# An earlier load for the last group of rows, and another order for the last two expert outputs

## The chip, the cores and the metric

The kernel runs on one core of a Trainium2 chip. The time is that of the whole program on the device, in microseconds (us). Times within the program are counted from its first instruction in one execution that the hardware profiler took; its span is the time from the first to the last instruction. TensorE (PE) does the matrix products, VectorE (DVE) and ScalarE (ACT) the work on elements, GpSimd (POOL) starts the indirect DMAs, and SyncE (SP) starts the plain ones.

## The reference

There are 6250 nodes with 256 float32 features each and 100,000 edges. The first half is a graph layer that needs only the in-degree of each node: four features of the degree, widened to 256, go through two linear layers with a ReLU between, and are added to x. The second half is a mixture of eight experts with two experts per node.

```python
x = x + h_gnn @ W2 + b2                       # the graph layer, h_gnn = relu(feats(degree) @ W1 + b1)
xn = layernorm(x) * gamma + beta
top_vals, top_idx = top_k(xn @ Wr + br, 2)
w = softmax(top_vals)
y = sum over the two experts e of  w[e] * (gelu(xn @ W1[e] + b1[e]) @ W2[e] + b2[e])
out = x + y
```

## The kernel before

**First part (to about 75 us).** The degrees are counted with one-hot products, and the degree features are written to DRAM, from where they are loaded back as columns.

**Graph layer and routing (about 85 to 205 us).** The nodes are cut into 49 tiles of 128, in seven groups of seven tiles. The x rows of a group lie in one of five ring buffers, `ring[g % 5]`, so groups 5 and 6 use the buffers of groups 0 and 1 again. For each tile, TensorE makes the hidden layer (L1166) and its product with W2 (L1175, L1177), VectorE adds that to the x rows in the ring (L968) and takes the statistics (L970). After a group's last tile, VectorE works out the norm; ScalarE normalizes (L614), TensorE transposes and makes the router's logits (L1186, L1195), and VectorE picks the two experts of each node and the row of the buffer `routed` to which it goes. GpSimd then scatters each tile of the ring twice, once for each of its two experts, with 14 indirect DMAs in a group (L518). The semaphore `sent[g % 5]` counts these.

SP's program is one list. In its loop over the groups (from L378) it stores the group's x rows to `out` in two parts (L384), loads features (`load_features`), loads two experts' W1 (`load_w1`, L375), and for groups 5 and 6 loads x rows (`load_x`, L346) once the scatters of the ring's former user have landed (L391). In this version group 6's rows are loaded in the round of group 4. Ahead of a group's first add, VectorE waits for that group's rows (L965).

While the last groups are routed, VectorE makes a table from the first four groups: which expert each of the first 20 expert tiles (slots) has, and where its rows lie in `routed`. SP waits for that table and for the scatters of groups 0 to 3 (L410 to L412), and then loads slots 0 and 1 into `xg` (L400).

**Experts (about 205 us to the end).** There are 56 slots of up to 256 rows. For slot s, TensorE transposes the rows (L1244), makes the first layer (L1257 to L1259, three products for each piece, a high part and two corrections), and then the second layer of slot s - 1 (L1273 to L1275). ScalarE does the gelu (L649), a rounded copy of its first half (L657), the affine of slot s + 1 (L630), and the scaling of the output of slot s - 2 by its routing weight (L662, `scale_y`), in that order. VectorE starts a step with the bias add of slot s - 2 (L1047, `bias_y`), which goes from the product's bank into the buffer `ybuf`, and then splits the gelu's output and the next slot's rows into high and low parts (L1017, L1019, L1028, L1030). GpSimd waits for the scaled output, does a tiny operation on `fence` (L529) and adds the 2 x 128 rows to `out` with two indirect DMAs (L545, `send_y`). A slot's scatter waits for those of the slot two before it, and for the slot just before it where that one has another expert.

The last four slots, 52 to 55, are written out in the programs of all engines (L563, L699 to L702, L1102 to L1106, L1300 to L1303). The bias adds of slots 54 and 55 come after VectorE's last step, and their scalings after ScalarE's last step. `hbuf` holds the gelu's output and is not used before the experts.

## Time and profile before

| | us |
|---|---|
| median of three runs | 581.52 |
| lowest and highest of them | 580.76, 582.16 |
| the profiled execution | 579.6 |
| its span | 577.7 |

Busy time of the engines in the span: TensorE 518.0 us (90%), VectorE 465.8 (81%), ScalarE 394.7 (68%), GpSimd 319.0 (55%). The mean granted clock of TensorE is 0.974 of full speed.

A time with a line number, such as L968, is that of an instruction of that line. In a timeline, a row gives the start, the duration, the engine, the line, the operation, what it writes and reads, how often, and in square brackets the time for which the engine was idle before it with what ended that idle time. The chain of waits is followed back from a last instruction to what released it, step by step. A named releaser is inferred: of several semaphores it is the one that came last by the profile.

### The profile page before, as it was taken

To read this page: it belongs to the slowest core of one execution; us is meant where nothing else is said; L and a number is where in the kernel's file an instruction comes from. 1 tells how busy PE (TensorE), PEld (TensorE's weight loads), DVE (VectorE), ACT (ScalarE), POOL (GpSimd) and SP (SyncE) were. 2 spreads that over 40 slices of the span, in tenths; PEclk is the share of its full clock that TensorE was granted. 3 is DMA by queue.
4 is the path that set the end of the run, shared out by engine and by line. 5 is a ranking of instruction groups with operands and counts; after the bars stand their busy time and mean duration, and the time that the engine had idled before them with its cause. 6 is when DMAs were issued, how large, how long until landed. Compare 5 with 4: busy or idle time off the path is not lost.

```text
span 577.7 us, 16081 instructions
## 1 busy us (share of the span) xinstructions
PE 518.0 (90%) x4773; PEld 488.8 (85%) x4774; DVE 465.8 (81%) x1205; ACT 394.7 (68%) x912; POOL 319.0 (55%) x304
## 2 busy tenths in 40 slices
PE   1779879999979986899999999999999999999990
PEld 1659875777767986899999999999999999999990
DVE  5999997677757878888888888888887887888860
ACT  3999602665645565587887887887877878878850
POOL 5000010047777771788888687545956645655565
PEclk9999889999997999799999999999999999999996
DMA  3930038358984482476565566543654553445534
GB/s 68 276 116 2 2 86 260 106 149 268 314 273 159 133 272 69 99 169 131 123 119 94 97 104 89 86 73 64 109 83 73 91 82 83 72 76 94 88 42 51
DMA packets 58190, 68.50 MB, mean 119 GB/s; under 512 B 12963, under 2 KB 44909, under 8 KB 58014
## 3 DMA queue, kind: packets, MB, share of 16 engines
q0 software_dynamic: 20736, 27.13, 26.9%
q1 hardware_dynamic: 37406, 40.78, 24.8%
q8 instruction: 24, 0.39, 0.3%
q14 instruction: 24, 0.20, 0.1%
HBM read 31.52 MB, written 36.34 MB: 117 GB/s over the span
## 4 chain that ended last, share of the span: by engine, by line
PE 61%; DVE 19%; issue 6%; POOL 5%; DMA 5%; ACT 1%; DVEq 1%; POOLq 0%; ACTq 0%; SPq 0%
PE bank L1257 9%; PE bank L1258 9%; PE bank L1259 9%; PE bank L1274 8%; PE bank L1275 8%; PE bank L1273 8%; DVE arena L732 6%; POOL routed L518 5%; PE bank L1244 4%; PE bank L1177 3%; DVE arena L736 2%; DMA arena<-in_x_dram 2%; DMA routed<-arena,dest 1%; DVE xtl L1019 1%; DMA arena<-in_dst_dram 1%
## 5 line engine op out<-in xcount | busy, mean ns | idle before, releaser
L545 POOL DMA_INDIRECT out_dram<-arena,y_row x108 | 185.9, 1721 | 31.1 <-issue 28.5
L649 ACT ACTIVATE hbuf<-bank,b1cur 128x256 f32<-128x256 f32 (+1 forms) x224 | 97.7, 463 | 71.8 <-PE bank L1259 67.7
L518 POOL DMA_INDIRECT routed<-arena,dest x98 | 101.2, 1033 | 75.3 <-DVE dest L870 45.7
L1257 PE MATMUL bank<-xth,w1cur 128*128 128x256 f32 (+1 forms) x448 | 128.7, 287 | 9.5 <-DVE xtl L1019 9.4
L1273 PE MATMUL bank<-w2h,hth 128*128 x432 | 125.8, 291 | 1.8 <-DVE htl L1030 1.8
L1259 PE MATMUL bank<-xth,w1cur 128*128 128x256 f32 (+1 forms) x448 | 127.2, 284 | 0.0
L1258 PE MATMUL bank<-xtl,w1cur 128*128 128x256 f32 (+1 forms) x448 | 127.1, 284 | 0.0
L1274 PE MATMUL bank<-w2l,hth 128*128 x432 | 121.3, 281 | 0.0
L1275 PE MATMUL bank<-w2h,htl 128*128 x432 | 121.3, 281 | 0.0
L1257 PEld LDWEIGHTS bank<-xth,w1cur 128*128 128x128 f32 x448 | 86.4, 193 | 12.1 <-DVE xtl L1019 5.7
L1258 PEld LDWEIGHTS bank<-xtl,w1cur 128*128 128x128 f32 x448 | 86.6, 193 | 0.0
L1259 PEld LDWEIGHTS bank<-xth,w1cur 128*128 128x128 f32 x448 | 86.5, 193 | 0.0
L1273 PEld LDWEIGHTS bank<-w2h,hth 128*128 128x128 f32 x432 | 81.5, 189 | 2.0 <-issue 2.0
L1274 PEld LDWEIGHTS bank<-w2l,hth 128*128 128x128 f32 x432 | 81.6, 189 | 0.0
L1275 PEld LDWEIGHTS bank<-w2h,htl 128*128 128x128 f32 x432 | 81.3, 188 | 0.0
L1030 DVE TENSOR_TENSOR htl<-hbuf,hth 128x512 fp32r<-128x512 f32 (+1 forms) x112 | 75.4, 673 | 6.7 <-ACT hth L657 3.7
L529 POOL TENSOR_TENSOR fence<-fence 128x1 f32<-128x1 f32 x56 | 26.9, 480 | 82.0 <-DMA out_dram<-arena,y_row 57.0
L1010 DVE TENSOR_TENSOR w1cur<-w1r,w1cur 128x1024 fp32r<-128x1024 f32 x56 | 68.8, 1229 | 0.0
L643 ACT CAST w1cur<-w1r 128x1024 fp32r x56 | 58.3, 1043 | 4.0 <-DVE slot_row L954 3.5
L630 ACT ACTIVATE arena<-bank,gb 128x256 f32<-128x256 f32 (+1 forms) x112 | 56.2, 553 | 0.4
L1177 PE MATMUL bank<-arena 128*128 128x256 f32 x196 | 52.3, 390 | 0.0
L662 ACT ACTIVATE arena<-arena,weight 128x256 f32<-128x256 f32 x108 | 49.2, 508 | 4.0 <-DVE arena L1047 4.0
(212 smaller groups left out, 910.8 us busy)
## 6 DMA issues: line engine op xcount, KB each, us to landing
xg<-routed SPq DMA_DIRECT2D x52, 259.0 KB, 2.9
arena<-in_x_dram SPq DMA_DIRECT2D x6, 896.0 KB, 7.3
w2l<-in_L_ffn_W_dram SPq DMA_DIRECT2D x1, 4096.0 KB, 19.0
w1r<-in_L_ffn_W_dram SPq DMA_DIRECT2D x8, 512.0 KB, 5.3
out_dram<-arena SPq DMA_DIRECT2D x7, 512.0 KB, 4.8
routed<-pad_rows SPq DMA_DIRECT2D x9, 259.0 KB, 3.8
out_dram<-arena SPq DMA_DIRECT2D x6, 384.0 KB, 3.0
out_dram<-arena,y_row POOLq DMA_INDIRECT x108
```

The source lines that it names most:

```text
L518: pool.indirect_dma_start(out=routed[:, :], out_offset=bass.IndirectOffsetOnAxis(dest[0:rows, g % RINGS, k, j:j + 1], 0), in_=ring[g % RIN ...
L545: pool.indirect_dma_start(out=out[:, :], out_offset=bass.IndirectOffsetOnAxis(y_row[:, row, h:h + 1], 0), in_=ybuf[:, q, h, :], in_offset= ...
L649: act.activation(hbuf[:, b, m, 0:n], bank[2 + 2 * b + m // 2][:, (m % 2) * TILE:(m % 2) * TILE + n], ACT.Gelu, bias=b1cur[:, b, m:m + 1]). ...
L1010: dve.tensor_tensor(w1cur[:, b, 1, :], w1r[:, bass.ds(e * EW, EW)], w1cur[:, b, 0, :].bitcast(F32), ALU.subtract).then_inc(S["wcur_low"], 1)
L1030: dve.tensor_tensor(htl[:, b, m, 0:n], hbuf[:, b, m, 0:n], hth[:, b, m, 0:n].bitcast(F32), ALU.subtract).then_inc(S["htl_ready"], 1)
L1177: mm = pe.matmul(o, g_t[:, t % 2, k, :], w2g[:, k, :], start=False, stop=(k == KD - 1))
L1257: pe.matmul(o, w1cur[:, b, 0, cols], xth[:, b, k, 0:n], start=(k == 0), stop=False)
L1258: pe.matmul(o, w1cur[:, b, 0, cols], xtl[:, b, k, 0:n], start=False, stop=False)
L1259: mm = pe.matmul(o, w1cur[:, b, 1, cols], xth[:, b, k, 0:n], start=False, stop=(k == KD - 1))
L1273: pe.matmul(o, hth[:, b, k, tok], high, start=(k == 0), stop=False)
L1274: pe.matmul(o, hth[:, b, k, tok], low, start=False, stop=False)
L1275: mm = pe.matmul(o, htl[:, b, k, tok], high, start=False, stop=(k == KH - 1))
```

## The change

Group 6's x rows no longer go into the ring but into `last_x`, a view of `hbuf`. SP loads them in the round of group 2, behind the W1 of experts 2 and 3, and group 5's rows as before in the round of group 3. VectorE's add for group 6 reads `last_x` and writes the ring; ahead of the group's first add it also waits for the scatters of group 1, whose ring it writes. GpSimd clears the last tile of `last_x` at the start, as it has fewer than 128 rows.

At the end, the scalings of slots 52 and 53 stand at the head of ScalarE's steps 54 and 55, ahead of the gelus, where they stood at their end. The outputs of slots 54 and 55 are handled by halves of 128 rows: TensorE writes the second half to another bank, VectorE adds the bias to each half by itself, ScalarE scales each half by itself, and GpSimd waits for each half and scatters it. In GpSimd's program the `fence` operation of these two slots stands ahead of the wait for the scaled output.

```diff
+        last_x = hbuf[:, :, :, :].rearrange("p b k n -> p (b k n)")[:, 0:GROUP * D].rearrange("p (j d) -> p j d", d=D)
...
             def load_x(g):
+                to = ring[g % RINGS][:, :, 0:D] if g + 1 < GROUPS else last_x
                 for rows, j, part in node_parts(x, GROUP * g, GROUP):
-                    sp.dma_start(ring[g % RINGS][0:rows, j, 0:D], part).then_inc(x_in[g % RINGS], 16)
+                    sp.dma_start(to[0:rows, j, :], part).then_inc(x_in[g % RINGS], 16)
...
-                if g >= 3 and g + 2 < GROUPS:
-                    sp.wait_ge(sent[g - 3], 32 * GROUP)
-                    load_x(g + 2)
+                if g == 2:
+                    sp.wait_ge(S["consts"], 1)
+                    load_x(GROUPS - 1)
+                if g == 3:
+                    sp.wait_ge(sent[0], 32 * GROUP)
+                    load_x(RINGS)
...
+            then(pool.memset(last_x[:, GROUP - 1, :], 0.0))
...
-            for q in range(4):
+            for q in range(2):
                 send_y(SLOT_TILES - 4 + q, q, (SLOT_TILES - 4 + q) % 8, SLOT_TILES - 3 + q, (SLOT_TILES - 4 + q) // 2)
+            for q in (2, 3):
+                s = SLOT_TILES - 4 + q
+                pool.wait_ge(y_sent[q % 2], 32 * (s // 2))
+                before = pool.value_load(sent_before[0:1, s:s + 1], min_val=32, max_val=16 * SLOT_TILES)
+                pool.wait_ge(y_sent[1 - q % 2], before)
+                carry_waits(s + 1)
+                for h in range(2):
+                    pool.wait_ge(S["y_ready"], 2 * s + 1 + h)
+                    pool.indirect_dma_start(out=out[:, :], out_offset=bass.IndirectOffsetOnAxis(y_row[:, s % 8, h:h + 1], 0),
+                                            in_=ybuf[:, q, h, :], in_offset=None,
+                                            compute_op=ALU.add).then_inc(y_sent[q % 2], 16)
...
             def expert_step(s, q, to_come=4, late=False):      # ScalarE
                 b, n = q % 2, rows_at(q, late)
+                if to_come <= 2:
+                    scale_y(s - 2, (q - 2) % 4)
                 gelu(s, b, 0, n)
...
-                if later(s, 2):
+                if to_come > 2 and later(s, 2):
                     scale_y(s - 2, (q - 2) % 4, rows_at(q - 2, late))
...
-            scale_y(SLOT_TILES - 2, 2)
-            scale_y(SLOT_TILES - 1, 3)
+            for q in (2, 3):
+                for h in range(2):
+                    act.wait_ge(S["yb_half"], 2 * (q - 2) + h + 1)
+                    act.activation(ybuf[:, q, h, :], ybuf[:, q, h, :], ACT.Copy, scale=weight[:, q, h:h + 1]).then_inc(S["y_ready"], 1)
...
+                        if g == GROUPS - 1:                      # VectorE, ahead of a group's first add
+                            dve.wait_ge(sent[g % RINGS], 32 * GROUP)
...
-                    dve.tensor_tensor(xr, xr, bank[6 + t % 2][:, 0:D], ALU.add).then_inc(S["x1_ready"], 1)
+                    dve.tensor_tensor(xr, xr if g + 1 < GROUPS else last_x[:, j, :], bank[6 + t % 2][:, 0:D], ALU.add).then_inc(S["x1_ready"], 1)
...
+            dve.wait_ge(S["weight_ready"], SLOT_TILES)
             for q in (2, 3):
-                bias_y(SLOT_TILES - 4 + q, q, experts[q], SLOT_TILES // 2 - 1)
+                dve.wait_ge(y_sent[q % 2], 32 * (SLOT_TILES // 2 - 2))
+                for h in range(2):
+                    dve.wait_ge(S["y_ps"], 2 * (SLOT_TILES - 4 + q) + 1 + h)
+                    dve.tensor_tensor(ybuf[:, q, h, :], bank[(2 if h else 6) + q % 2][:, h * D:(h + 1) * D],
+                                      b2_bc[:, bass.ds(experts[q] * D, D)], ALU.add).then_inc(S["yb_half"], 1)
...
-            def layer2(s, b, n=TILE):
+            def layer2(s, b, n=TILE, halves=False):
...
+                    if halves and h:
+                        o = bank[2 + b][:, h * D:(h + 1) * D]
...
-                    layer2(s - 1, 1 - b, rows_at(q - 1, late))
+                    layer2(s - 1, 1 - b, rows_at(q - 1, late), halves=last)
...
-            layer2(SLOT_TILES - 1, 1)
+            layer2(SLOT_TILES - 1, 1, halves=True)
```

## Rows read from the trace of the kernel before

**Rows 1.** The page, chain that ended last: shares of the span by engine.
```profile
PE 61%; DVE 19%; issue 6%; POOL 5%; DMA 5%; ACT 1%; DVEq 1%; POOLq 0%; ACTq 0%; SPq 0%
```

**Rows 2.** Chain of waits, 160 to 212 us: start, duration, what.
```profile
156.33 7.18 DMA routed<-arena,dest
...
163.94 9.59 DMA arena<-in_x_dram
...
206.82 0.14 DVE lead L999
```

**Rows 3.** Timeline of VectorE, 140 to 200 us.
```profile
154.76 0.42 DVE L968 TENSOR_TENSOR arena<-arena,bank 128x256 f32<-128x256 f32 x1 [0.61 <-PE bank L1177]
...
166.55 0.42 DVE L968 TENSOR_TENSOR arena<-arena,bank 128x256 f32<-128x256 f32 x1 [1.26 <-PE bank L1177]
...
173.55 0.42 DVE L968 TENSOR_TENSOR arena<-arena,bank 128x256 f32<-128x256 f32 x1 [5.24 <-DMA arena<-in_x_dram]
...
185.75 0.42 DVE L968 TENSOR_TENSOR arena<-arena,bank 128x256 f32<-128x256 f32 x1 [1.34 <-PE bank L1177]
...
199.03 0.27 DVE L954 CAST slot_row<-arena 128x20 int32<-128x20 f32 x1
```

**Rows 4.** Two stretches: us, busy PE, PEld, DVE, ACT, POOL; granted clock, DMA share, GB/s.
```profile
138.00:140.00 2.00, 2.00 (x17) 1.79 (x16) 1.60 (x10) 0.76 (x2) 1.39 (x3) 1.00 0.39 136
174.00:176.00 2.00, 1.88 (x5) 1.21 (x5) 1.79 (x9) 0.27 (x1) 1.55 (x2) 0.50 0.45 161
```

**Rows 5.** Timeline of GpSimd, 100 to 240 us: last scatters of groups 0 and 3.
```profile
138.49 0.97 POOL L518 DMA_INDIRECT routed<-arena,dest  x1 [0.30 <-issue]
...
191.98 0.97 POOL L518 DMA_INDIRECT routed<-arena,dest  x1 [0.30 <-issue]
```

**Rows 6.** Timeline of SP's queue, 85 to 215 us: DMA issues.
```profile
126.30 0.91 SPq L375 DMA_DIRECT2D w1r<-in_L_ffn_W_dram  x2
...
142.34 0.38 SPq L346 DMA_DIRECT2D arena<-in_x_dram  x1
...
200.33 1.53 SPq L400 DMA_DIRECT2D xg<-routed  x2
```

**Rows 7.** Timeline of GpSimd, 0 to 90 us: first instruction after the constants.
```profile
74.37 1.77 POOL L510 DMA_DIRECT2D arena<-arena  x3 [28.66 <-DVE arena L771]
```

**Rows 8.** Timeline of TensorE, 198 to 206 us: first expert tile's transpose.
```profile
204.94 0.63 PE L1244 MATMUL bank<-ident,xg 128*128 128x128 f32 x4 [1.72 <-DMA xg<-routed]
```

**Rows 9.** Timeline of VectorE, 545 to 578 us.
```profile
549.43 0.69 DVE L1047 TENSOR_TENSOR arena<-bank,arena 128x512 f32<-128x512 f32 x1
...
553.06 0.50 DVE L1017 CAST xth<-arena 128x512 fp32r<-128x512 f32 x1 [0.55 <-ACT arena L630]
...
555.40 0.69 DVE L1047 TENSOR_TENSOR arena<-bank,arena 128x512 f32<-128x512 f32 x1
...
559.05 0.69 DVE L1030 TENSOR_TENSOR htl<-hbuf,hth 128x512 fp32r<-128x512 f32 x1
...
563.51 0.69 DVE L1047 TENSOR_TENSOR arena<-bank,arena 128x512 f32<-128x512 f32 x1 [2.14 <-PE bank L1275]
```

**Rows 10.** Timeline of ScalarE, 545 to 578 us.
```profile
550.12 0.84 ACT L649 ACTIVATE hbuf<-bank,b1cur 128x256 f32<-128x256 f32 x2 [1.07 <-PE bank L1259]
...
553.37 0.91 ACT L662 ACTIVATE arena<-arena,weight 128x256 f32<-128x256 f32 x2
...
558.45 0.91 ACT L662 ACTIVATE arena<-arena,weight 128x256 f32<-128x256 f32 x2
```

**Rows 11.** Timeline of GpSimd, 545 to 578 us.
```profile
555.00 0.40 POOL L529 TENSOR_TENSOR fence<-fence 128x1 f32<-128x1 f32 x1 [1.67 <-ACT arena L662]
...
560.07 0.19 POOL L529 TENSOR_TENSOR fence<-fence 128x1 f32<-128x1 f32 x1 [0.97 <-DMA out_dram<-arena,y_row]
560.72 1.56 POOL L545 DMA_INDIRECT out_dram<-arena,y_row  x1 [0.46 <-issue]
...
570.17 1.55 POOL L545 DMA_INDIRECT out_dram<-arena,y_row  x1 [0.31 <-issue]
```

More of the change, by code:

```diff
@@ L52 @@
     xt_ps xn_ready xth_ready xt_ready lead_step lead_ready tanh_ready weight_ready h_ps h_ready hth_first hth_second htl_ready
-    y_ps yb_ready y_ready carried
+    y_ps yb_ready yb_half y_ready carried
 """.split()
@@ L245, in gnn_ffn_kernel @@
         steps_b = w1r[:, 0:cols_b * LO // 2].bitcast(BF16).rearrange("p (c j t) -> p c j t", j=LO, t=QUAD)
+        last_x = hbuf[:, :, :, :].rearrange("p b k n -> p (b k n)")[:, 0:GROUP * D].rearrange("p (j d) -> p j d", d=D)
+        assert GROUPS - RINGS == 2 and 2 * KH * TILE >= GROUP * D
         at_b2 = 2 * RW + 2 * KD * TILE
```

## The prediction

> **What bounds the kernel now.** I read the page's chain first, then the chain of waits around the one hole in it, then the timelines of the engines that meet there and at the end. The chain is TensorE's for 61% of the span and a DMA's for 5% [rows 1]. The second half is a steady train of expert tiles in which TensorE hardly waits, and nothing of the change lies there. So the two places that it touches are to be judged each by its own last wait.
>
> The first is the GNN stage. The chain runs from the last scatter of group 1 (issued at 156.33, landed 7.18 later, 163.51) into the x rows of group 6 (their second DMA issued at 163.94, the rows there 9.59 later) and into VectorE's first add of that group [rows 2]. VectorE stood idle for 5.24 us before that add at 173.55 [rows 3]; TensorE ran dry behind it, and in the stretch that follows its granted clock reads 0.50, the 1.2 GHz level, where it reads 1.00 before [rows 4].
>
> The second is the tail. TensorE's last product is out shortly before 563.51 [rows 9], but GpSimd still issues scatters until 570.17 + 1.55 = 571.72: six scatters, from 560.72 to 570.17, that is (570.17 - 560.72) / 5 = 1.89 us apart, each 1.55 long with 0.31 to the next, and a fence here and there [rows 11]. From 560.72 on GpSimd is the bound, and not TensorE, VectorE or ScalarE.
>
> **Part 1, the early load.** With the rows there early, VectorE is free at 173.55 - 5.24 = 168.31. What is late next is the product of tile 42: at the same place one group earlier VectorE waited 0.61 for it before its add at 154.76 [rows 3]. So the first add of group 6 moves to 168.92, a gain of 4.63. It also has a new wait, on all scatters of group 1: they landed at 163.51 [rows 2], 5.4 us before it is wanted. The wait stands in VectorE's order with the group's norm and routing behind it and TensorE two tiles behind that, so it would cost its whole lateness; I take zero.
>
> From there to the last tile's add the kernel needed 185.75 - 173.55 = 12.20, partly at the half clock; the same six steps of group 5 took 166.55 - 154.76 = 11.79 at the full one [rows 3]. Without the hole the clock does not fall: 0.41 more. Together **5.04**. After the last tile VectorE works almost without a gap (norm, two routings, tables) up to the table of early slots (199.03 + 0.27 = 199.30) [rows 3] and the first expert step (206.82) [rows 2]; that moves as a whole, to 194.26 and 201.78.
>
> Does something with a fixed time stand in the way? SP's first expert loads also wait for the scatters of groups 0 to 3. GpSimd's pace is its own and does not move: the last of these 56 is issued at 191.98 [rows 5]. How long it takes to land is not shown. Group 0's last took at most 142.34 - 138.49 = 3.85 (SP's load issued behind it) [rows 5, 6]; group 1's took 7.18, in a crowded stretch [rows 2]. Between these I take 3.85, since by then x, features and w1 are all loaded. Then it is there at 195.83, 1.6 after the table. From table to issue SP took 200.33 - 199.30 = 1.03 [rows 3, 6], and the rows came 4.61 after that (TensorE's transpose at 204.94, which waited for that DMA) [rows 8]. So they come at 195.83 + 1.03 + 4.61 = 201.47, and VectorE wants them at 201.78. It fits, with 0.3 to spare: 5.0. With 7.18 they come at 204.80, 3.0 too late, and the gain is **2.0**. That is the lower end; the upper is 5.3 (5.24 and the wait of 0.61 partly gone).
>
> What the load costs where it now stands: two DMAs on SP behind the w1 load of 126.30 + 0.91, so at about 127.2; each takes 0.38 to issue [rows 6], and SP then only waits for later tiles. Its semaphore wait (constants) was met before 74. Even with the 9.59 that the load took at its old place it lands at 136.8, before the last scatter of group 0 is issued (138.49) and in time for a stretch where the DMA engines are 0.39 busy [rows 4, 5]. So I cost it at nothing here; if the cover is gone, the price is the last rival's. The extra memset on GpSimd stands ahead of an idle time of 28.66 us [rows 7]: nothing. The add reads another buffer of the same shape: nothing.
>
> **Part 2, the tail.** Four edits: the scaling of slots 52 and 53 ahead of the gelus, the bias adds in halves, the second half in another bank, and GpSimd's fence ahead of the waits for the halves of slots 54 and 55.
>
> Since GpSimd issues back to back from 560.72, only what brings the first scatter of slot 53 forward counts. Its fence at 560.07 is put down to a DMA [rows 11]. But slot 52's fence at 555.00 comes 0.72 after the end of its scaling (553.37 + 0.91 = 554.28), and slot 53's comes 0.71 after its own (558.45 + 0.91 = 559.36) [rows 10, 11]: I read both as waits for the scaling. Even if the DMA is right, slot 52's scatters move: GpSimd had idled 1.67 before that fence, so the DMA lands up to 1.67 earlier too.
>
> Now ScalarE. Slot 52's bias add ends at 549.43 + 0.69 = 550.12 [rows 9], just when the gelus of slot 54 could start (550.12) [rows 10]. The scaling takes 0.91 there, so these gelus and all behind them come about 0.96 later: the split of x for slot 55 at 554.02 for 553.06. VectorE then works without a gap to the bias add of slot 53, which moves from 555.40 to 556.36 and ends at 557.05 [rows 9]. Scaling of slot 53, now ahead of the gelus: 557.07 to 557.99, for 559.36. Gain **1.37**, and with it all six scatters.
>
> What is late next? The gelus of slot 55 wait for that scaling. They come some 1.7 later, so VectorE's last split ends at 559.05 + 0.69 + 1.70 = 561.44 [rows 9] and TensorE's last product comes at most those 1.7 later than before. The add (0.42) and the scaling (half of 0.91) of slot 54's first half follow by 562.3, and GpSimd wants it at 560.72 - 1.37 + 2 x 1.89 = 563.1. The last half is there at 563.51 + 1.7 + 0.42 + 0.46 = 566.1, and it is wanted at 570.17 - 1.37 = 568.8. So TensorE's loss is hidden by GpSimd; without that cover it would be up to those 1.7 us. Halves cost VectorE two adds of about 0.42, as the adds of that shape [rows 3], for one of 0.69 [rows 9]: 0.15 each, hidden likewise. For the same reason halves and the second bank gain nothing: GpSimd is not ready for them.
>
> Bounds of part 2: above, the whole idle time before the fences of slots 52 and 53, 1.67 + 0.97 = 2.6 [rows 11]; below, nothing gained and the two new waits each cost a gap of 0.31 [rows 11], -0.6. I take 1.3, nearest to the scaling's rows.
>
> **Sum.** 5.0 + 1.3 = 6.3. The profiled execution took 579.6 (span 577.7 and 1.9 around it) and should come to 573.3. It lies 1.9 below the median of the runs, 581.52, to which the same 6.3 applies: **575.2**. The shown runs lie within 0.12% of their median; I call 0.2%, 1.2 us, the least that can be told from no change.
>
> **Rivals.**
> - *The expert stage stays tied to the scatters.* If group 3's last scatter lands like group 1's, part 1 gives 2.0: 581.5 - 3.3 = 578.2. For it: SP waits for exactly these, GpSimd's pace does not change, and only 0.3 us are spare. Against it: the crowd that went with the 7.18 is gone by then.
> - *The tail gives nothing* (the DMA before slot 53's fence is the real wait and does not move, or the new waits cost): 581.5 - 5.0 + 0 to 0.6 = 576.5 to 577.1. For it: the row names a DMA. Against: the equal 0.72 and 0.71.
> - *The change doesn't do what it says*: the hole only passes to another wait of the same tile (group 1's scatters until 173.5). Then the tail alone is left, 580.2. Against it: these landed at 163.51, and the load that moves away comes after them, not before.
> - *Slower: the crowd moves forward.* The load now sits among w1, stores and scatters from 127 on. If it holds up group 0's scatters, SP issues group 5's rows late, and the hole opens at tile 35 (154.76) instead, clock and all. Had these rows the 9.59 of group 6's, they would land at 142.34 + 9.6 = 151.9, 2.8 before they are wanted; a delay of 3.3 (group 0 landing like group 1) makes 155.3 and costs 0.5. It decides only beyond 154.76 + 6.3 = 161.1, that is 18.7 after 142.34, nearly twice the longest landing here; with twice 9.59 the time is 582. The rule in the Trainium skill that speaks for this rival is in "DMA: Bandwidth & Descriptors", section "Issuing engines are not separate DMA queues": DMAs started from SP and from GpSimd run on the same 16 engines and interleave, so an early load is not a free one. By that rule the scatters slow down wherever the load is put; the trace agrees as far as 3.85 against 7.18 goes.
>
> **How the numbers follow.** Forecast 0.70, between 574.2 and 576.4. Tied to the scatters 0.13; no gain in the tail 0.09; only the tail 0.05; slower 0.03. The range from 574.0 (5.3 + 1.5, and half of the runs' spread) to 578.4 takes in the first three cases. Faster by more than 0.2%: 0.70 + 0.13 + 0.09 and a little of the fourth, 0.92; within it 0.05; slower 0.03.
>
> **What would show it.** Right: VectorE's first add of group 6 near 169 with about 0.6 idle before it, put down to TensorE; no stretch at 0.50 between 172 and 179; the last tile's add near 180.7, the first expert loads issued near 196.9, the first weights of the experts 5 us earlier; at the end ScalarE's scaling ahead of the gelus, TensorE's last product one to two us nearer to the end of GpSimd's scatters, slot 53's fence 0.7 after its scaling. Wrong: a wait on a routed DMA before group 6's first add; an idle time on x rows before 155; the transpose of the first expert tile waiting several us for its rows; scatters at the end with gaps above 1.9, waiting for ScalarE.

## The result, and the profile after

The changed kernel took 573.22 us (median of four executions, 572.79 to 574.09), against 581.14 for the kernel before beside it (four, 579.25 to 582.16): a ratio of 0.9869, interval 0.9841 to 0.9898. It is faster, as forecast, but 0.8 us below the lower end of the forecast range (574.0). The profiled execution of the changed kernel is the longest of its four (574.09, span 572.2), that of the kernel before (579.6, span 577.7) is quicker than three of its four. So between the two profiles there are 5.5 us, and between the medians 7.9.

In these views TensorE's transposes have moved from line 1244 to 1274, the keep-warm matmuls from 1211 to 1241, the adds of x from 968 to 993, and ScalarE's scaling from 662 to 681, with 725 for the new halves.

The chain that ended last, shares by engine, where [rows 1] had 19% on VectorE and 5% on GpSimd:

```profile
PE 60%; DVE 14%; POOL 10%; issue 7%; DMA 5%; ACT 1%; POOLq 1%; DVEq 0%; ACTq 0%; SPq 0%
```

GpSimd's share has doubled. In the chain of waits, 120 to 212 us, its row scatters stand one after another from 121.74 on, and behind the last of group 3:

```profile
191.89 2.65 DMA routed<-arena,dest
194.63 0.49 SPq L403
195.65 0.38 SPq L407
196.83 5.46 DMA xg<-routed
```

So GpSimd's pace now sets when the first expert loads start. VectorE's timeline, 150 to 200 us (start, us, instruction, idle time before it and what ended that), answers to [rows 3]:

```profile
154.67 0.42 DVE L993 TENSOR_TENSOR arena<-arena,bank 128x256 f32<-128x256 f32 x1 [0.61 <-PE bank L1207]
...
168.86 0.42 DVE L993 TENSOR_TENSOR arena<-hbuf,bank 128x256 f32<-128x256 f32 x1 [0.64 <-PE bank L1207]
...
180.36 0.42 DVE L993 TENSOR_TENSOR arena<-hbuf,bank 128x256 f32<-128x256 f32 x1 [1.28 <-PE bank L1207]
...
193.63 0.18 DVE L977 CAST slot_row<-arena 128x20 int32<-128x20 f32 x1
```

The hole is closed: the first add of group 6 waits 0.64 for TensorE instead of 5.24 for its rows. The last tile's add is 5.39 earlier, the tables 5.40. SP's queue, 120 to 200 us, against [rows 6]:

```profile
127.16 1.96 SPq L350 DMA_DIRECT2D hbuf<-in_x_dram  x2
...
144.62 0.37 SPq L350 DMA_DIRECT2D arena<-in_x_dram  x1
...
195.65 1.55 SPq L407 DMA_DIRECT2D xg<-routed  x2
```

The first line is the early load, the second the rows of group 5, issued 2.28 later than before, the third the first expert loads, 4.68 earlier. The table was ready at 193.63 + 0.18 = 193.81; it was the scatters that SP waited for last. What the experts then meet is new. TensorE's timeline, 198 to 212 us:

```profile
199.43 0.63 PE L1274 MATMUL bank<-ident,xg 128*128 128x128 f32 x4 [1.61 <-DMA xg<-routed]
...
202.34 1.12 PE L1274 MATMUL bank<-ident,xg 128*128 128x128 f32 x4 [1.61 <-DMA xg<-routed]
203.24 5.73 PE L1241 MATMUL bank<-three 128*128 128x128 bf16 x60
208.78 0.36 PE L1287 MATMUL bank<-xth,w1cur 128*128 128x256 f32 x1
```

and its windows (us, busy time of each engine, granted clock, DMA share, GB/s), the hole's stretch [rows 4] and the entry:

```profile
174.00:176.00 2.00, 2.00 (x16) 1.79 (x14) 1.76 (x8) 1.47 (x4) 1.63 (x2) 1.00 0.36 133
...
198.00:202.00 4.00, 1.30 (x16) 1.14 (x16) 2.83 (x12) 0.17 (x2) 3.14 (x3) 0.88 0.95 236
202.00:204.00 2.00, 1.66 (x12) 1.60 (x13) 1.21 (x3) 0.94 (x3) 1.39 (x3) 0.50 0.96 384
...
206.00:208.00 2.00, 2.00 (x23) 2.00 (x21) 1.90 (x8) 0.90 (x1) 1.70 (x2) 0.53 0.90 305
```

Where it read 0.50 behind the hole, the clock reads 1.00 now. But TensorE waits twice for rows at the entry of the experts, busy 1.30 of 4 us, and the clock falls to 0.50, the 1.2 GHz level. The 60 keep-warm matmuls take 5.73 there, for 3.51 in the kernel before. The first transpose is 5.51 earlier than in [rows 8], the second only 3.92; at slot 5 only 3.2 us of that are left, and 3.9 from slot 22 to the end of the train. Part of the gain of the hole is lost at the entry.

The tail, 544 to 574 us, against [rows 9 to 11]. GpSimd's timeline:

```profile
554.46 0.19 POOL L537 TENSOR_TENSOR fence<-fence 128x1 f32<-128x1 f32 x1 [0.98 <-ACT arena L681]
555.11 1.55 POOL L553 DMA_INDIRECT out_dram<-arena,y_row  x1 [0.46 <-issue]
...
564.58 1.55 POOL L581 DMA_INDIRECT out_dram<-arena,y_row  x1 [0.30 <-issue]
```

ScalarE's, the scalings of slots 52 and 53:

```profile
546.24 0.91 ACT L681 ACTIVATE arena<-arena,weight 128x256 f32<-128x256 f32 x2 [1.09 <-DVE arena L1072]
...
552.83 0.91 ACT L681 ACTIVATE arena<-arena,weight 128x256 f32<-128x256 f32 x2 [2.57 <-DVE arena L1072]
```

and VectorE's, the bias add of slot 53:

```profile
552.12 0.68 DVE L1072 TENSOR_TENSOR arena<-bank,arena 128x512 f32<-128x512 f32 x1
```

Slot 53's fence comes 0.72 after its scaling (553.74), which now stands ahead of the gelus, and the last scatter starts 5.59 earlier where the train was 3.91 earlier: the tail gave 1.68.

### The profile page after: what moved, and what is told of

It is laid out like the page before. It is cut to its first block, busy times and chain, and to the rows that moved or that the text cites. A ratio compares the mean times of both kernels' runs of the same rounds, so it can differ in the third digit from the quotient of the medians.

```text
span 572.2 us, 16082 instructions
## 1 busy us (share of the span) xinstructions
PE 519.6 (91%) x4773; PEld 491.2 (86%) x4774; DVE 465.8 (81%) x1207; ACT 394.2 (69%) x912; POOL 321.7 (56%) x305
## 4 chain that ended last, share of the span: by engine, by line
PE 60%; DVE 14%; POOL 10%; issue 7%; DMA 5%; ACT 1%; POOLq 1%; DVEq 0%; ACTq 0%; SPq 0%
POOL routed L526 9%; PE bank L1287 9%; PE bank L1288 9%; PE bank L1289 9%; PE bank L1306 7%; PE bank L1307 7%; PE bank L1305 7%; DVE arena L755 6%; PE bank L1274 4%; PE bank L1241 3%; PE bank L1207 2%; DMA out_dram<-arena,y_row 2%; DVE arena L759 2%; DMA xg<-routed 1%; DMA arena<-in_dst_dram 1%
## 5 line engine op out<-in xcount | busy, mean ns | idle before, releaser
L553 POOL DMA_INDIRECT out_dram<-arena,y_row x104 | 180.7, 1738 | 30.8 <-issue 28.1
L526 POOL DMA_INDIRECT routed<-arena,dest x98 | 103.1, 1053 | 75.2 <-DVE dest L893 45.6
L1207 PE MATMUL bank<-arena 128*128 128x256 f32 x196 | 50.5, 380 | 0.0
L681 ACT ACTIVATE arena<-arena,weight 128x256 f32<-128x256 f32 x104 | 47.5, 510 | 3.7 <-DVE arena L1072 3.7
```

Of the source, the lines that this page charges most:

```text
L526: pool.indirect_dma_start(out=routed[:, :], out_offset=bass.IndirectOffsetOnAxis(dest[0:rows, g % RINGS, k, j:j + 1], 0), in_=ring[g % RIN ...
L553: pool.indirect_dma_start(out=out[:, :], out_offset=bass.IndirectOffsetOnAxis(y_row[:, row, h:h + 1], 0), in_=ybuf[:, q, h, :], in_offset= ...
L1207: mm = pe.matmul(o, g_t[:, t % 2, k, :], w2g[:, k, :], start=False, stop=(k == KD - 1))
```

## The experiments

Sixteen runs, on four chips; the kernel before, beside each batch: 581.59 (runs 1 to 4), 581.65 (5 to 8), 579.87 (9 to 12), 581.62 (13 to 16). The stages are differences of marks on VectorE's timeline: "hole", first add of tile 41 to that of tile 42; "to last", on to that of tile 48; "entry", selection of the first layer's weights for slot 0 to that for slot 5; "16-22", the same between these slots; "tail", slot 55 to the start of the last scatter. The ratio is that of the means. Each kernel has one profile, so a stage is that of one execution.

| profile | median us (executions), range | ratio [95%] | hole | to last | entry | 16-22 | tail |
|---|---|---|---|---|---|---|---|
| before | 581.14 (4), 579.3-582.2 | | 7.00 | 12.20 | 37.81 | 39.18 | 19.49 |
| after | 573.22 (4), 572.8-574.1 | 0.9869 [0.9841, 0.9898] | 2.40 | 11.50 | 39.95 | 38.46 | 17.81 |
| e1 before again | 580.59 (12), 579.1-582.4 | 0.9981 [0.9955, 1.0006] | 7.63 | 11.47 | 38.32 | 38.73 | 19.48 |
| e2 early load | 576.85 (12), 575.4-580.5 | 0.9925 [0.9894, 0.9956] | 2.41 | 11.66 | 38.43 | 40.03 | 19.48 |
| e3 tail | 579.87 (12), 577.6-582.2 | 0.9970 [0.9944, 0.9996] | 7.14 | 12.67 | 38.09 | 39.73 | 17.82 |
| e4 after again | 575.12 (6), 573.9-577.6 | 0.9891 [0.9846, 0.9937] | 2.41 | 11.55 | 38.81 | 40.09 | 17.82 |
| e5 after, third | 575.66 (6), 572.3-579.7 | 0.9880 [0.9837, 0.9924] | 2.41 | 11.50 | 38.31 | 42.63 | 17.82 |
| e6 load in round 1 | 574.23 (6), 572.2-578.2 | 0.9880 [0.9836, 0.9924] | 2.41 | 11.51 | 38.42 | 38.45 | 17.82 |
| e7 warm after table | 575.62 (8), 572.4-579.4 | 0.9897 [0.9862, 0.9933] | 2.41 | 11.53 | 36.72 | 39.62 | 17.82 |
| e8 all three | 575.58 (11), 572.2-580.7 | 0.9890 [0.9855, 0.9925] | 2.41 | 11.51 | 36.76 | 45.36 | 17.83 |
| e9 order alone | 579.12 (1) | | 6.86 | 11.65 | 38.53 | 38.44 | 19.11 |
| e10 halves alone | 577.43 (1) | | 6.25 | 11.52 | 37.36 | 38.57 | 19.50 |
| e11 two tiles earlier | 573.20 (6), 571.5-574.9 | 0.9885 [0.9860, 0.9910] | 2.41 | 11.50 | 38.05 | 38.46 | 17.83 |
| e12 and warm entry | 571.61 (6), 570.2-573.2 | 0.9860 [0.9836, 0.9883] | 2.41 | 11.53 | 36.78 | 37.24 | 17.82 |
| e13 after, same chip | 574.37 (6), 573.5-579.2 | 0.9889 [0.9849, 0.9929] | 2.41 | 11.59 | 38.37 | 39.36 | 17.83 |
| e14 two tiles, same chip | 574.01 (6), 573.4-575.1 | 0.9871 [0.9840, 0.9901] | 2.40 | 11.59 | 37.92 | 38.41 | 17.83 |
| e15 and warm, same chip | 572.38 (6), 570.8-574.8 | 0.9837 [0.9803, 0.9871] | 2.41 | 11.57 | 36.58 | 37.30 | 17.83 |
| e16 before with two tiles | 581.12 (12), 579.5-582.7 | 0.9985 [0.9963, 1.0007] | 6.95 | 12.27 | 40.04 | 38.42 | 19.48 |

**The two parts, each alone (e1 to e4).** The kernel before again; the change without its tail; the tail alone; the changed kernel again.

> The kernel before, unchanged, to see how its executions differ. The forecast took its 6.3 us from one execution (579.6) and applied it to the median of others (581.5). Theory A (the spread of before lies in the hole ahead of group 6: how late the rows come, and for how long TensorE stays at half clock behind it): the granted clock falls with the time, slow executions of 581 to 582 have a mean clock of 0.970 or less, quick ones of 579.5 have 0.974 or more, and the profile of a slow one shows the first add of group 6 later than 173.55. Theory B (the spread has nothing to do with the hole): the clock does not follow the time, and in a slow execution the first add of group 6 comes at 173.5 as before.

> Part 1 alone: the early load of group 6, with the tail as before. By the forecast's own terms it is 5.0 us faster than before, 576.1 against 581.1. Theory A (the hole costs ordinary executions about 2 us more than the profiled one): 6 to 6.5 faster, about 574.8. Theory B: 5.0 or, with the half clock at the start of the experts that the profile after shows, 3.9; 576 to 577.

> Part 2 alone: the tail's new order and halves, with the late load as before. The forecast has 1.3 for it; the profile after shows 5.6 at the end against 3.9 in the steps before it, so 1.7. Both theories: 1.3 to 1.7 faster, 579.4 to 579.8. Theory A adds that its executions keep the spread of before (about 3 us from lowest to highest); theory B expects no more from it than from the early load alone.

> The changed kernel, unchanged, beside the others on the same chip: 573.2. Its four executions so far had a clock of 0.971 with 574.1 and of 0.976 to 0.980 with 572.8 to 573.4; the profile of the slowest shows TensorE at half clock from 201 to 207, ahead of the first expert product. If that is its only spread, a profile of an execution with 0.979 shows no such stretch, the first expert product about 1.5 us earlier than 208.8, and the steps of the experts 5 us ahead of before and not 3.9.

Measured beside 581.59: -1.0 for the unchanged kernel, -4.7 for the early load, -1.7 for the tail, -6.5 for both. The parts add up within the 1.0 that the unchanged kernel shows against itself, and their sum is near the forecast's 6.3. The table is sharper: the hole is 2.40 or 2.41 wherever the load is early, and the tail 17.81 to 17.83 with the edit and 19.48 to 19.50 without. So with the change neither part makes the executions differ. With the load late the hole does: with the way to the last tile it takes 17.8 to 19.8 (six profiles). Of e1's two theories neither fits whole: the hole varies, but the clock does not follow the time (0.966 to 0.977 in the four quickest executions, 0.974 in the slowest). And the unchanged kernel's twelve executions alone spread over 3.3 us; the three runs that the forecast knew spread over 1.4.

**The crowd and the entry (e5 to e8).** The changed kernel once more, and three edits of it. e6:

```diff
-                if g == 2:
+                if g == 1:
                     sp.wait_ge(S["consts"], 1)
                     load_x(GROUPS - 1)
```

e7, and e8, which is e6 with both of these:

```diff
+            keep_warm(28)             # e8 alone; and 12 and 60 below become 36 and 36
             turn_x(0, 0, 16)
...
             for q in range(4):
+                if q == 2:
+                    keep_warm(80)
                 expert_step(q, q, 16 * ((q + 1) // 2 + 1))
```

> The changed kernel, unchanged, once more beside before. It gave 573.22 (four executions) at first and 575.12 (six) later, before 581.14 and 581.3. Theory A (the forecast's sum of 6.3 is right and the first median a quick draw): the median of these executions lies at 574.5 to 575.5 with before at 581 to 581.6, a gain of 6 to 6.5. Theory B (the sum was too small by 1.5, as the first median says): 573.0 to 573.8, a gain of about 8.

> The changed kernel with the early load one round earlier still: SP issues it in the round of group 1, behind the W1 of experts 0 and 1 (near 113.5), not in the round of group 2 (127.2). It tells whether the load crowds the scatters of group 0. In the changed kernel SP issued group 5's rows at 144.62, 2.3 later than before (142.34), though all that precedes is on time, and in one execution tile 35 came 0.8 late. If the crowd is the cause, they are issued near 142.3 again and tile 35 is on time (154.7, or 64.8 after the first add); the time falls by 0 to 0.8 against the changed kernel. If it isn't, they stay at 144.6.

> The changed kernel with 80 idle products of 128 columns on TensorE ahead of slot 2's first layer, where it waits 4.7 us for VectorE (which makes the table of late slots then) in every profile so far, and runs at half clock for some 6 us after it. They fill the wait (80 x 0.055 = 4.4) and change nothing else. If the half clock there costs what its rows say (6 us at half speed is 3 us of work, of which what VectorE and ScalarE do meanwhile is hidden), the time falls by 1.5 to 3. If VectorE is the bound of those steps anyway, it stays within 0.5.

> The changed kernel with the load in round 1, the 80 idle products ahead of slot 2, and idle products also where TensorE waits for the rows of slots 0 and 1 (28 ahead of the first transpose, 36 for 12 between the two, 36 for 60 behind them). In the profile of the changed kernel the second of these waits let the clock fall to half from 201 to 207, so that the 60 products behind it took 5.73 us for 3.51 and the first expert product came at 208.8. If the gain of the early load is given back there, it comes at 206.5 or earlier in every execution and the time falls by another 0.5 to 1 against the variant with the 80 products alone; if VectorE's work on the late table hides it (it ends at 211.1), by less than 0.3.

e5 lies near its theory A: 6.0 below the kernel before, and not the 8 of the first median.

The load one round earlier undoes the crowding: group 5's rows are issued 1.6 to 2.2 us after tile 28's add (e6, e8, e12, e15), as in the kernels with the late load (1.5 to 2.6), instead of 3.4 to 5.2. It gives nothing that can be told (574.23 against 575.66, intervals alike), because the rows come in time either way: in all 18 profiles tile 35's add waits 0.61 for TensorE and not for its rows. In e4 these were issued at 146.52, and that add came 0.77 late, but by another way than the prediction's last rival has it. ScalarE's normalization, which may not overwrite the x rows before their store to `out` has landed, waited for such a store, and TensorE for ScalarE:

```profile
145.43 1.09 ACT L633 ACTIVATE arena<-arena,nmean,rstd 128x256 f32<-128x256 f32 x2 [1.94 <-DMA out_dram<-arena]
```

At that place it waited 0.26 in the first profile, 0.53 in e14 and at most 0.1 in all others. So the crowd has a small price, paid at a wait that no rival named. The forecast had put it at nothing with the 0.39 of [rows 4]. That row is of 138 to 140 us; the load runs from 127 on, and there the kernel before has (windows):

```profile
132.00:136.00 4.00, 3.58 (x35) 3.11 (x33) 3.73 (x19) 2.19 (x6) 2.96 (x4) 1.00 1.01 300
```

The rule that was cited with that rival (the Trainium skill, "DMA: Bandwidth & Descriptors", section "Issuing engines are not separate DMA queues": DMAs of all issuing engines run on the same 16 engines and interleave) agrees with the 2.28 of the first profile, and with its absence in e6.

e7 and e8 puzzled me. With them the entry takes about 2 us less (36.7 against 38.3 to 40.0), so that e8's profile stands 6 us ahead of the kernel before from slot 6 to slot 16; and the medians did not move. e7 has the 2 us without the matmuls around the transposes, and its clock still falls between these (0.56 at 202 to 204). So they come from the 80 matmuls ahead of slot 2. What e8 won is gone at slot 22 in its profile, which is of one of its slower executions (578.48). TensorE, windows of the changed kernel:

```profile
318.00:324.00 6.00, 6.00 (x53) 6.00 (x52) 5.10 (x13) 4.82 (x12) 4.43 (x5) 1.00 0.39 70
324.00:330.00 6.00, 6.00 (x53) 6.00 (x53) 5.15 (x13) 4.82 (x11) 5.53 (x4) 1.00 0.70 106
```

and of e8:

```profile
318.00:324.00 6.00, 4.21 (x36) 4.01 (x35) 1.60 (x5) 3.26 (x9) 1.88 (x3) 1.00 0.35 72
324.00:330.00 6.00, 3.20 (x15) 3.21 (x16) 5.02 (x13) 1.60 (x4) 5.23 (x6) 0.56 0.56 64
```

In e8 TensorE runs dry in the middle of the train, and then at half clock. GpSimd's timeline at that place in e8:

```profile
322.15 0.19 POOL L537 TENSOR_TENSOR fence<-fence 128x1 f32<-128x1 f32 x1 [3.97 <-DMA out_dram<-arena,y_row]
```

and VectorE's:

```profile
322.32 0.69 DVE L1072 TENSOR_TENSOR arena<-bank,arena 128x512 f32<-128x512 f32 x1 [5.44 <-PE bank L1307]
```

That row names TensorE, but the product that this add reads was out at 315.4. The add also waits until the scatters of the slot four before it have landed, and it starts 0.17 after the fence. So it does in e5, the changed kernel's slowest execution (579.66), where GpSimd, VectorE and TensorE read plainer:

```profile
323.75 0.19 POOL L537 TENSOR_TENSOR fence<-fence 128x1 f32<-128x1 f32 x1 [2.31 <-DMA out_dram<-arena,y_row]
323.92 0.69 DVE L1072 TENSOR_TENSOR arena<-bank,arena 128x512 f32<-128x512 f32 x1 [2.71 <-DMA out_dram<-arena,y_row]
328.40 0.38 PE L1287 MATMUL bank<-xth,w1cur 128*128 128x256 f32 x1 [1.87 <-DVE xtl L1044]
```

All 18 profiles have that wait of GpSimd's fence for landed scatters, between 311 and 328, 2.3 to 4.9 us long. It reaches TensorE in six of them (e2, e3, e4, e5, e7, e8; TensorE waits 0.8 to 4.6 us), and these six have the longest slots 16 to 22, 39.6 to 45.4 us, where the others have 39.4 or less. e3 has the late load, so this is not the early load's doing alone. Whether it reaches TensorE depends on how late GpSimd is when it meets it. And GpSimd is late: from its first output scatter (about 229 here) to its last row scatter, some 80 us later, it alternates 22 row scatters of 1.2 us with 22 output scatters of 1.75, and waits for ScalarE's scaled tiles only 2.5 of 80.24 us in the kernel before, 3.3 in the changed one, 0.5 in e7 and 0.2 in e8. Slots 0 to 17 are GpSimd's nearly as much as TensorE's.

**What the tail is made of (e9, e10).** The change's two scalings moved ahead of the gelus, and nothing else of it; then the rest of the tail without these.

```diff
+                if to_come <= 2:
+                    scale_y(s - 2, (q - 2) % 4)
                 gelu(s, b, 0, n)
...
-                if later(s, 2):
+                if to_come > 2 and later(s, 2):
                     scale_y(s - 2, (q - 2) % 4, rows_at(q - 2, late))
```

> The kernel before with one of the tail's edits: ScalarE scales slots 52 and 53 ahead of the gelus of slots 54 and 55; no halves, no second bank, fence where it was. From the weights' selection of slot 55 on VectorE to the start of the last scatter took 119.48 to 119.49 us in three executions without the new tail and 117.81 to 117.82 in three with it: the tail gives 1.66 us and this stretch reads to some hundredths, so one look is enough. Theory A (as predicted): the order gives all of it and the halves nothing, 117.8. Theory B: the order lets the first scatters start earlier, but the last ones then wait for the whole tiles of slots 54 and 55, which come later than before (their gelus stand behind the scalings): 118.3 to 119.5, with an idle time of GpSimd before the fence of slot 54 or 55 put down to ScalarE.

> The kernel before with the other edits of the tail: bias adds, scalings and scatters of slots 54 and 55 by halves, the second half in another bank, the fence ahead of these waits; the scalings of slots 52 and 53 stay behind the gelus. Same stretch as in the run of the order alone. Theory A (as predicted): nothing gained, 119.4 to 119.6, since GpSimd is already back to back from slot 53 on. Theory B (the halves share the gain): 118.5 to 119.2. If the order alone and the halves alone add to less than 1.66 together, each needs the other.

The tail of the kernel before is 19.48 or 19.49. The order alone makes 19.11, the halves alone 19.50, both 17.82. (The two expectations have this stretch 100 us too long, a slip in writing: 119.48 there is 19.48 here.) Neither is worth much; each needs the other. Which of the other edits the order needs (the halves, the bank or the place of the fence) was not run. GpSimd with the order alone:

```profile
558.35 0.19 POOL L529 TENSOR_TENSOR fence<-fence 128x1 f32<-128x1 f32 x1 [0.98 <-ACT arena L662]
...
563.45 0.19 POOL L529 TENSOR_TENSOR fence<-fence 128x1 f32<-128x1 f32 x1 [1.02 <-ACT arena L662]
...
569.75 1.55 POOL L545 DMA_INDIRECT out_dram<-arena,y_row  x1 [0.30 <-issue]
```

and ScalarE of the same kernel:

```profile
561.80 0.91 ACT L662 ACTIVATE arena<-arena,weight 128x256 f32<-128x256 f32 x2 [2.06 <-DVE arena L1049]
```

Slot 53's fence is 1.7 earlier, as wanted. But slot 54's fence now waits 1.02 for the scaling of the whole tile (561.80 to 562.71), where GpSimd had no gap before: ScalarE's delayed gelus have reached it. In the changed kernel the first scatter of slot 54 needs only one half. With the halves alone, GpSimd still starts where slot 53 lets it:

```profile
557.87 0.19 POOL L529 TENSOR_TENSOR fence<-fence 128x1 f32<-128x1 f32 x1 [0.97 <-DMA out_dram<-arena,y_row]
...
567.97 1.55 POOL L573 DMA_INDIRECT out_dram<-arena,y_row  x1 [0.30 <-issue]
```

These two lines are 10.10 apart, as in [rows 11].

**Is GpSimd the hidden bound? (e11, e12).** One constant: the number of tiles of group 5 that GpSimd scatters ahead of its first output scatter, where it idled 6.12 us in the changed kernel. e12 has e8's edits with it.

```diff
-BETWEEN = 3
+BETWEEN = 5
```

> The changed kernel with one constant changed: five tiles of group 5 instead of three are scattered on GpSimd before its first output scatter, so two tiles (4 scatters) leave the stretch in which row scatters and output scatters alternate. Theory G (GpSimd is the hidden bound of slots 0 to 17: it idles for data only 0.2 to 3.3 of some 81 us between its first output scatter and its last row scatter, and where it is late, TensorE runs dry about 315 to 330): the 5.1 us of the four scatters fit into its idle time of 6.12 before the first output scatter, the last row scatter starts some 5 us earlier, from slot 16 to slot 22 VectorE's marks stay at 38 to 39 us, and the executions lose their upper tail: median 572 to 574, highest under 577. Theory D (the executions differ for another reason, GpSimd has slack enough): median 575 to 576 and a spread of 5 to 7 us as in the changed kernel's twelve later executions (572.3 to 579.7, median 575.3).

> The same constant, and with it what was tried before as all three: x rows of group 6 loaded in SP's round 1, TensorE kept busy at the entry of the experts and behind the late tables. Alone these brought the expert stage forward to 6 us ahead of the unchanged kernel at slots 6 to 16, and gave it back between slots 16 and 22 (45.4 us in its profile against 38.5). Theory G: with GpSimd relieved the 2.5 us of the entry are kept: median 570 to 572, below the run of the constant alone by 1.5 to 3. Theory D: 574 to 576, no different from the run of the constant alone.

Both medians came as the theory of GpSimd had it. But on that chip the kernel before was faster too, and less spread, so that the ratio of e11 said nothing. Hence the last four.

**The same on one chip (e13 to e16).**

> The changed kernel on the same chip as the next three. Theory of the stretch: median about 575, 1.5 to 2.5 above the run with the constant; ratio to the kernel before 0.988 to 0.991. Theory of the chip: within 0.7 of the run with the constant, and the ratio to the kernel before the same as there.

> The changed kernel with five tiles of group 5 scattered ahead of the first output scatter instead of three. Theory of the stretch: ratio to the kernel before 0.985 to 0.987, spread of its executions under 4 us, slots 16 to 22 in 38 to 39 us. Theory of the chip: ratio and spread as the changed kernel's beside it.

> The same with the load in SP's round 1 and TensorE kept busy at the entry and behind the late tables. Theory of the stretch: 1.5 to 2 below the run with the constant alone, ratio to the kernel before 0.982 to 0.985, since GpSimd no longer takes back what the entry gains. Theory of the chip: within 0.7 of the changed kernel, as it was without the constant (575.58 against 575.66).

> The kernel before with the constant alone. It idled 12.05 us on GpSimd ahead of its first output scatter, so the four scatters fit there with room to spare. Theory of the stretch: if GpSimd bounds slots 0 to 17 there too (it idled for data 2.5 of 80.24 us), the kernel gains 0.5 to 2 and loses its highest executions. Theory of the chip, and also if only the faster kernel is bound there: within 0.3 of the kernel before.

The constant alone takes 0.4 us off the median (574.01 against 574.37), not the 1.5 to 2.5 expected: on the median that theory missed. What it takes away is the upper end. Twelve executions with it (e11, e14) lie within 571.5 to 575.1; of the changed kernel's 22, from 572.3 to 579.7, nine lie above 575.1. (On the chip of e13 and e14 alone it is two of six against none.) Slots 16 to 22 take 38.41 and 38.46. And it lets the gain of the keep-warm matmuls pass: e12 is 1.6 below e11, e15 1.6 below e14, where e8 without the constant was level with e5. The executions of e5 and e8 spread over 7.4 and 8.5 us, so the times alone would not settle GpSimd's part; the profiles do: TensorE's wait behind GpSimd's fence is in six of the thirteen without the constant and in none of the five with it. TensorE at the entry in e12, to compare with the windows above:

```profile
202.00:204.00 2.00, 2.00 (x36) 1.99 (x34) 1.04 (x6) 1.11 (x3) 1.69 (x2) 1.00 0.97 392
...
206.00:208.00 2.00, 2.00 (x19) 2.00 (x19) 1.97 (x5) 1.73 (x4) 1.63 (x2) 1.00 0.94 340
```

In the kernel before, the constant gives nothing that can be told: 0.5 on the median, ratio 0.9985, interval 0.9963 to 1.0007, which leaves both theories open. The kernel of e12 and e15 is the best of all that ran: in e15 572.38, ratio 0.9837 [0.9803, 0.9871], 2.0 below the changed kernel on the same chip.

## Why the prediction missed, step by step

- **The hole (right).** The first add of group 6 was forecast at 168.92 and came at 168.86; over all profiles hole and way to the last tile are 18.94 (mean of the six without the early load, 17.8 to 19.8) against 13.95 (mean of the twelve with it), so 5.0 gained on the mean, for 5.04. The new wait on group 1's scatters never showed.
- **The lag of group 3's scatters (safe, mis-sized).** SP issued the expert loads at 195.65, not 196.86. The chain has the landing 2.65 after the last issue, where I took 3.85. The scatters still come last, as forecast: SP issues 1.84 after the table, for 1.03 before. The rival of 2.0 falls.
- **"That moves as a whole" (failed in the first profile, by less on the mean).** The forecast carried 5.0 through the entry of the experts unchanged, and looked only at the rows of slot 0. In the first profile those of slot 1 took 5.46 to come, and the second transpose is 3.92 earlier. The entry took 2.15 longer, and slots 16 to 22 gave 0.73 back. So the 5.5 between the profiles are 5.29 for the hole and 1.67 for the tail, less 2.15, plus 0.73. About 1.0 of the 2.15 goes with the half clock: from slot 1 to slot 2 it is 9.5 to 9.7 us in the four profiles where that lasts longest (after, e5, e13, e16), and 8.5 to 8.7 in all others. It isn't shown to come from the early load, as e16 has none, nor has e9, whose clock falls there too. Without constant and keep-warm edits the entry takes 38.3 to 40.0 with the load (mean of six 38.7) and 37.4 to 38.5 without (mean of five 38.0), so some 0.7 are lost on the mean. The 36.6 to 36.8 of e7, e8, e12 and e15 win back something else, a wait ahead of slot 2, which the kernel before has too (4.59 us, and the clock at 0.50 behind it).
- **"Halves and the second bank gain nothing: GpSimd is not ready for them" (failed).** The order alone gives 0.38, not 1.37. I had worked out when the halves of slot 54 would be ready, and found them in time; I did not do the same sum for the whole tile, which is what the sentence claimed. By the forecast's own numbers it would have been ready at 561.44 + 0.69 + 0.91 = 563.0, the fence 0.72 later and the scatter 0.65 behind that (560.72 - 560.07), at 564.4, and it was wanted at 563.1: 1.3 too late, which is what the change has over e9. There GpSimd waits 1.02 for it.
- **The size of the tail (too small).** 1.67 in every profile, for 1.3. The mis-sized term is the shift of slot 53's bias add: 0.96 was added through all of ScalarE's and VectorE's steps, but the add ended at 552.80, only 0.62 later against the train (552.80 + 3.91 = 556.71 for 556.09). Most of the 0.34 was taken up on ScalarE, whose gelus of slot 54 start 0.84 later and whose affine 0.70; VectorE's split is 0.69 later. 1.37 + 0.34 is what the fence moved.
- **From one profile to the median, and the lower end (failed; this is what put the time outside).** "The same 6.3 applies" to the median, with half of the runs' spread, 0.7, below it. Three runs within 1.4 us were taken for the spread of the kernel. It is larger: 572.3 to 579.7 over 22 executions of the changed kernel, and against the kernel before beside it the gain was 7.9, 6.5, 6.0 and 7.3 in four sessions. The median of the 18 later executions is 575.1, that of all 22 574.4. In the profiles the spread is made in four places: ahead of tile 0's add (89.5 to 91.3 us), on the way from there to tile 7's (9.3, and 10.9 in e3, e5 and e11), at the entry, and in slots 16 to 22 (38.5 to 42.6 us in the changed kernel's profiles), where I had written "nothing of the change lies there". The other stages differ by 0.8 or less from profile to profile, but for the late load's hole with the way to the last tile (2.0) and slots 5 to 16 (2.1). The first two places, up to 3 us together, come before all that the change does but a memset, and why they differ isn't known. That the later gains of 6.0 to 7.3 lie so near 6.3 is in part luck: a tail sized 0.4 too small stands against an entry that keeps some 0.7.

One thing stays open. All four first executions lay at or below 574.1, and only 4 of the 18 later ones did, so a lucky draw alone is an unlikely account; the chip's part (1.8 us between chips for the kernel before) can't be told from it. Nor did any profile catch one of the kernel before's executions of 583 to 587, so what these lose isn't known.

## What to carry to other kernels

When a stall is removed early, ask which engine has the least slack in the stage that follows, not only which is busiest: an engine that waits for data 3 us in 80 can take the next gain for itself. When two edits are meant for the same wait, work out each one's end without the other before calling one of them worthless. And a few runs that agree say little about the next few: give the range the spread that a stage with little slack can make.

## What was not expected of the hardware

- Issuing can be the bound. The Trainium skill, "DMA: Bandwidth & Descriptors", section "Issuing engines are not separate DMA queues", says that the sequencer's time to start a DMA is usually small beside the DMA. Here it isn't: 1.2 us for a row scatter and 1.75 for an output scatter, and 0.30 between two, fill GpSimd's 80 us but for the 0.2 to 3.3 in which it waits for ScalarE, while the DMA engines are 0.65 busy (changed kernel, 228 to 309 us).
- The same issue takes different times: row scatters among the output scatters take 0.98 to 1.96 us in the kernel before, and the mean over the 22 of that stretch is 1.19 to 1.28 from profile to profile.
- The granted clock can fall at small gaps too, and not always. In the first profile it read 0.50 behind two waits of 1.61, as it had behind the hole of 5.24. Behind one wait for the first rows it stayed at 1.00 in the kernel before (1.72) and in e2 (2.10), and read 0.50 in e9 (1.74) and e4 (2.00). It was 1.00 in e8, e12 and e15, where more keep-warm matmuls stood around the two transposes.
